# Eight kept gates, sums in PSUM and chunks by three in a two-layer graph kernel

### Which function is being tuned?

```python
# layer 0, per batch b; EPS = 1e-12
Ws = 0.5 * (W + jnp.swapaxes(W, -1, -2))      # W is adj
A = jax.nn.sigmoid(U @ U.T)                   # the gates, the same for all batches
K = Ws * A[None, :, :]
deg = jnp.maximum(K.sum(axis=-1), EPS)
d = jax.lax.rsqrt(deg)
K = K * d[:, :, None] * d[:, None, :]
y0 = w_scale * jnp.einsum('bnm,bmc->bnc', K, x)
x = layernorm(x + y0)
# layer 1, applied with the same adj
support = jnp.einsum('bnf,fo->bno', x, weight)
out = jnp.einsum('bmn,bmo->bno', adj, support) + bias
return layernorm(x + out)
```

### What was edited?

In batch 0 the sigmoids of eight chunks (all 512 wide) go to a buffer `kept` in SBUF; in later batches the matmul and the sigmoid of these chunks are left out. For these chunks, in all batches, VectorE writes the sum into the turned PSUM bank and multiplies that by the kept gate into the rows. Turned blocks and gates each have three banks in place of two (the third ones are `ps_c` and `ps_v`, which also hold the column sums and turned results), so that the column sums now wait for all forty sums. VectorE and the window's plan take the chunks as one alone and then by three; in batch 0's build TensorE still goes by two. BEHIND spreads the same 17 pieces over 14 groups. The loops of all engines are written out.

```diff
--- before.py
+++ after.py
@@ -35,7 +35,8 @@
 LEAD = 7
 
 
-BEHIND = (1, 0, 0, 1, 1, 1, 1, 1, 1, 1, 1, 1, 1, 1, 1, 1, 1, 1, 1, 0)
+KEPT = (4, 10, 13, 16, 19, 22, 25, 28)
+BEHIND = (1, 0, 1, 1, 1, 2, 1, 1, 2, 1, 1, 2, 2, 1)
 NEXT_BY = (1, 2, 2)
 STORE_AT = 2
 BY_ONES = 2
@@ -81,13 +82,19 @@
     return out
 
 
+def chunk_groups(chunks):
+
+    return [[0]] + [list(range(c, c + 3)) for c in range(1, len(chunks), 3)]
+
+
 def window_plan(T, chunks):
 
     n = IN_MIX + LEAD
+    groups = chunk_groups(chunks)
     plan = [("piece", IN_MIX), ("piece", IN_MIX + 1), ("turn", 0)] + [("piece", k) for k in range(IN_MIX + 2, n)]
-    for c in range(0, len(chunks), 2):
-        plan += [("chunk", c), ("chunk", c + 1), ("gate", c), ("gate", c + 1)]
-        for _ in range(BEHIND[c // 2]):
+    for group, behind in zip(groups, BEHIND):
+        plan += [("chunk", c) for c in group] + [("gate", c) for c in group]
+        for _ in range(behind):
             plan.append(("piece", n))
             n += 1
     return plan, n
@@ -110,6 +117,12 @@
     NP = len(pieces)
     ONES_FROM = T - BY_ONES
     SUMMED = sum(1 for j, g, _ in chunks if 0 < j < ONES_FROM and CHUNK * g < j)
+    passing = [c for c in range(NCH) if c not in KEPT]
+
+    def gates_by(b, c):
+
+        return c + 1 if b == 0 else NCH + len(passing) * (b - 1) + sum(1 for k in passing if k <= c)
+
     first_of_row = {}
     for c, (j, _, _) in enumerate(chunks):
         first_of_row.setdefault(j, c)
@@ -146,6 +159,7 @@
         kt_more = sb("kt_more", [P, KT - 2, CW])
         kt = [shared[:, T * C:T * C + CW], shared[:, T * C + CW:T * C + 2 * CW],
               kt_more[:, 0, :], kt_more[:, 1, :]]
+        kept = sb("kept", [P, len(KEPT), CW])
         yt = sb("yt", [P, 2, CW])
         ut = sb("ut", [P, G // 2, CW])
         sums = sb("sums", [P, CW])
@@ -236,6 +250,9 @@
 
             return a.rearrange("q (p t) -> q p t", t=T)
 
+        turn_banks = [ps_t[:, 0, :], ps_t[:, 1, :], ps_c[:, :]]
+        gate_banks = [ps_a[:, 0, :], ps_a[:, 1, :], ps_v[:, :]]
+
         def by_tile(ps):
 
             return ps[:, :, :].rearrange("p b n -> p (b n)").bitcast(BF16).rearrange("q (t p) -> q p t", t=T)
@@ -301,7 +318,7 @@
             sp.dma_start(xs[:, 0], x_tiles[0]).then_inc(x_in[0], 16)
             behind_the_mix(0, 0, 0, spread_before=False)
             behind_the_spread(0, 0, 0, spread_before=False)
-            with sp.Fori(0, B // 2 - 1) as t:
+            for t in range(B // 2 - 1):
                 behind_the_mix(2 * t + 1, t, 1)
                 behind_the_spread(2 * t + 1, t, 1)
                 behind_the_mix(2 * t + 2, t + 1, 0)
@@ -338,7 +355,7 @@
 
             column_sums(0, 0)
             column_sums(1, 1)
-            with pool.Fori(0, B // 2 - 1) as t:
+            for t in range(B // 2 - 1):
                 column_sums(2 * t + 2, 0)
                 column_sums(2 * t + 3, 1)
 
@@ -348,32 +365,39 @@
 
                 j, g, blocks = chunks[c]
                 w = P * len(blocks)
-                buf = c % 2
+                bank = turn_banks[c % 3]
                 if first_of_row[j] == c:
                     pe.wait_ge(adj_in[place(j, par)], loads(j, b, t, 1))
-                if c >= 2:
-                    pe.wait_ge(sum_done, NCH * b + c - 1)
+                if c - 3 in KEPT:
+                    pe.wait_ge(k_done, NCH * b + c - 2)
+                elif c >= 3:
+                    pe.wait_ge(sum_done, NCH * b + c - 2)
                 for k, i in enumerate(blocks):
-                    last = pe.transpose(ps_t[:, buf, k * P:(k + 1) * P],
+                    last = pe.transpose(bank[:, k * P:(k + 1) * P],
                                         rows[:, place(i, par), j * P:(j + 1) * P], ident[:, :])
                 last.then_inc(flip_ready, 1)
 
             def gate_chunk(b, c):
 
+                if b > 0 and c in KEPT:
+                    return
                 j, g, blocks = chunks[c]
                 w = P * len(blocks)
-                if c < 2:
-                    if not (isinstance(b, int) and b == 0):
+                if c >= 3:
+                    pe.wait_ge(k_done, NCH * b + c - 2)
+                elif not (isinstance(b, int) and b == 0):
+                    if c < 2:
                         pe.wait_ge(y_out, G * b)
-                else:
-                    pe.wait_ge(k_done, NCH * b + c - 1)
-                pe.matmul(ps_a[:, c % 2, 0:w], u_left[:, j * P:(j + 1) * P], u_right[:, g * CW:g * CW + w],
+                    else:
+                        pe.wait_ge(n0_step, N0_STEPS * (G * b - 1) + Y_READ)
+                pe.matmul(gate_banks[c % 3][:, 0:w], u_left[:, j * P:(j + 1) * P], u_right[:, g * CW:g * CW + w],
                           start=True, stop=True).then_inc(gate_ready, 1)
 
             def column_sums(b, par, j):
 
                 if j == ONES_FROM:
                     pe.wait_ge(acc_step, SUMMED * (b + 1))
+                    pe.wait_ge(sum_done, NCH * (b + 1))
                     for g in range(G):
                         pe.matmul(ps_c[32 * g:32 * g + 32, :], ones[:, :], shared[:, g * CW:(g + 1) * CW],
                                   start=True, stop=False, skip_group_check=True)
@@ -388,6 +412,7 @@
 
             def turn_sums(b):
                 pe.wait_ge(col_out, b + 1)
+                pe.wait_ge(k_done, NCH * (b + 1))
                 if not (isinstance(b, int) and b == 0):
                     pe.wait_ge(n0_step, N0_STEPS * G * b)
                 for k in range(CHUNK):
@@ -531,7 +556,7 @@
             close_build(0, 0)
             mix_batch(0, 0, 0, False)
             window(0, 0, 0)
-            with pe.Fori(0, B // 2 - 1) as t:
+            for t in range(B // 2 - 1):
                 mix_batch(2 * t + 1, t, 1, True)
                 window(2 * t + 1, t, 1)
                 mix_batch(2 * t + 2, t + 1, 0, True)
@@ -555,8 +580,11 @@
             def gates(b, spread):
                 for c, (j, g, blocks) in enumerate(chunks):
                     w = P * len(blocks)
-                    act.wait_ge(gate_ready, NCH * b + c + 1)
-                    act.activation(ps_a[:, c % 2, 0:w], ps_a[:, c % 2, 0:w], ACT.Sigmoid).then_inc(gate_done, 1)
+                    if b > 0 and c in KEPT:
+                        continue
+                    act.wait_ge(gate_ready, gates_by(b, c))
+                    to = kept[:, KEPT.index(c), :] if c in KEPT else gate_banks[c % 3][:, 0:w]
+                    act.activation(to, gate_banks[c % 3][:, 0:w], ACT.Sigmoid).then_inc(gate_done, 1)
                     if c == CLEAR_AT and spread:
                         clear_sums()
 
@@ -622,7 +650,7 @@
             mix_batch(0, False)
             build(1)
             spread_out(0)
-            with act.Fori(0, B // 2 - 1) as t:
+            for t in range(B // 2 - 1):
                 mix_batch(2 * t + 1, True)
                 build(2 * t + 2)
                 spread_out(2 * t + 1)
@@ -653,22 +681,25 @@
                     w = P * len(blocks)
                     k = rows[:, place(j, par), g * CW:g * CW + w]
                     dve.wait_ge(flip_ready, NCH * b + c + 1)
-                    dve.tensor_tensor(k, k, ps_t[:, c % 2, 0:w], ALU.add).then_inc(sum_done, 1)
+                    both = turn_banks[c % 3][:, 0:w]
+                    dve.tensor_tensor(both if c in KEPT else k, k, both, ALU.add).then_inc(sum_done, 1)
 
                 def multiply(c):
                     j, g, blocks = chunks[c]
                     w = P * len(blocks)
                     k = rows[:, place(j, par), g * CW:g * CW + w]
-                    dve.wait_ge(gate_done, NCH * b + c + 1)
+                    if b == 0 or c not in KEPT:
+                        dve.wait_ge(gate_done, gates_by(b, c))
                     dve.wait_ge(sum_done, NCH * b + c + 1)
-                    dve.scalar_tensor_tensor(k, k, 1.0, ps_a[:, c % 2, 0:w], ALU.mult, ALU.mult,
+                    left, gate = (turn_banks[c % 3][:, 0:w], kept[:, KEPT.index(c), :]) if c in KEPT else (k, gate_banks[c % 3][:, 0:w])
+                    dve.scalar_tensor_tensor(k, left, 1.0, gate, ALU.mult, ALU.mult,
                                              accum_out=row_sums[:, j, g:g + 1]).then_inc(k_done, 1)
 
-                for c in range(0, NCH, 2):
-                    add(c)
-                    add(c + 1)
-                    multiply(c)
-                    multiply(c + 1)
+                for group in chunk_groups(chunks):
+                    for c in group:
+                        add(c)
+                    for c in group:
+                        multiply(c)
 
             def degrees(b, t, par):
                 base = DEG_STEPS * b
@@ -807,7 +838,7 @@
             mix_batch(0, 0, False)
             build(1, 1)
             degrees(1, 0, 1)
-            with dve.Fori(0, B // 2 - 1) as t:
+            for t in range(B // 2 - 1):
                 mix_batch(2 * t + 1, 1, True)
                 build(2 * t + 2, 0)
```

### What does the profiler show before the change?

How to read it: one execution, slowest core, us unless ns; L and a number is a source line. 1 busy time by engine, 2 the same in 40 slices (tenths; PEclk the granted TensorE clock), 3 DMA queues, 4 the chain that set the end, 5 groups by cost and what they waited for, 6 DMA issues and landing times.

```text
span 976.0 us, 17773 instructions
## 1 busy us (share of the span) xinstructions
PE 914.9 (94%) x5114; PEld 422.9 (43%) x5152; DVE 668.3 (68%) x2017; ACT 349.0 (36%) x694; POOL 240.2 (25%) x230
## 2 busy tenths in 40 slices
PE   4779999999999999999999999999999999999985
PEld 3434444444443544445444444434444354444521
DVE  5964389674996559764696829956498655977425
ACT  4423434332442434334343333424243243433400
POOL 1820047000650008200281004700065000820000
PEclk8989999999999999999999999999999999999998
DMA  8934796477845787467964679647784578733810
GB/s 342 390 159 118 214 341 234 173 205 240 329 155 212 218 304 261 125 229 209 362 227 163 205 239 336 218 178 200 251 322 152 218 222 307 251 105 96 249 45 21
DMA packets 98244, 215.34 MB, mean 221 GB/s; under 512 B 40672, under 2 KB 53088, under 8 KB 81760
## 3 DMA queue, kind: packets, MB, share of 16 engines
q1 hardware_dynamic: 97696, 214.07, 64.5%
q10 hardware_dynamic: 448, 0.07, 0.0%
HBM read 209.91 MB, written 4.19 MB: 219 GB/s over the span
## 4 chain that ended last, share of the span: by engine, by line
PE 82%; DVE 11%; issue 3%; DMA 2%; ACT 1%; SPq 0%; another core or an unknown queue 0%; DVEq 0%
PE ps_a L431 26%; PE ps_o L466 18%; PE ps_t L406 13%; PE ps_t L357 12%; PE ps_a L370 5%; PE ps_v L453 2%; DMA rows<-in_adj 2%; PE ps_o L478 2%; DVE rows L664 2%; DVE rows L656 1%; PE ps_c L383 1%; PE ps_o L485 1%; PE ps_c L378 1%; DVE shared L697 1%; ACT ps_a L559 1%
## 5 line engine op out<-in xcount | busy, mean ns | idle before, releaser
L336 POOL TENSOR_TENSOR shared<-shared,rows 128x512 f32<-128x512 f32 (+2 forms) x224 | 239.5, 1069 | 620.4 <-DVE rows L664 604.6
L466 PE MATMUL ps_o<-rows,xs 128*64 128x512 f32 x1024 | 258.4, 609 | 4.3 <-DVE xs L730 3.3
L559 ACT ACTIVATE ps_a<-ps_a 128x512 f32<-128x512 f32 (+2 forms) x320 | 152.3, 516 | 247.3 <-PE ps_a L370 211.7
L656 DVE TENSOR_TENSOR rows<-rows,ps_t 128x512 f32<-128x512 f32 (+2 forms) x320 | 179.6, 602 | 9.2 <-PE ps_t L357 6.6
L664 DVE SCALAR_TENSOR_TENSOR rows<-rows,ps_a 128x512 f32<-128x512 f32 (+2 forms) x320 | 182.1, 603 | 3.0 <-ACT ps_a L559 1.4
L357 PE MATMUL ps_t<-ident,rows 128*128 128x128 f32 x1088 | 159.7, 286 | 22.5 <-DVE rows L656 16.1
L357 PEld LDWEIGHTS ps_t<-ident,rows 128*128 128x128 f32 x1088 | 119.0, 143 | 136.8 <-DVE rows L656 106.8
L431 PE MATMUL ps_a<-rows,shared 128*64 128x512 f32 (+3 forms) x704 | 168.2, 514 | 6.8 <-DVE shared L697 4.6
L406 PEld LDWEIGHTS ps_t<-ident,rows 128*128 128x128 f32 x960 | 103.9, 141 | 101.2 <-issue 55.6
L406 PE MATMUL ps_t<-ident,rows 128*128 128x128 f32 x960 | 144.4, 282 | 0.0
L719 DVE TENSOR_TENSOR square<-ps_v,d_out 128x256 f32<-128x256 f32 x32 | 13.5, 423 | 165.5 <-PE ps_v L453 165.5
(11 more groups left out here) (78 smaller groups left out, 504.0 us busy)
## 6 DMA issues: line engine op xcount, KB each, us to landing
rows<-in_adj SPq DMA_DIRECT2D x128, 1024.0 KB, 6.9
rows<-in_adj SPq DMA_DIRECT2D x224, 256.0 KB, 5.3
rows<-in_adj SPq DMA_DIRECT2D x32, 192.0 KB, 3.3
xs<-in_x SPq DMA_DIRECT2D x8, 512.0 KB, 6.8
rows<-in_adj SPq DMA_DIRECT2D x32, 128.0 KB, 2.5
out<-xs SPq DMA_DIRECT2D x7, 512.0 KB, 4.8
rows<-in_adj SPq DMA_DIRECT2D x32, 64.0 KB, 2.0
out<-xs SPq DMA_DIRECT2D x2, 256.0 KB, 2.6
```

The lines of the kernel that those rows point to most:

```text
L336: pool.tensor_tensor(acc, acc, rows[:, place(j, par), g * CW:g * CW + w], ALU.add).then_inc(acc_step, 1)
L466: last = pe.matmul(ps_o[C * q:C * q + C, h, :], xs[:, par, m, :], rows[:, place(m, par), g * CW:(g + 1) * CW], start=(m == spread_order[0] ...
L559: act.activation(ps_a[:, c % 2, 0:w], ps_a[:, c % 2, 0:w], ACT.Sigmoid).then_inc(gate_done, 1)
L656: dve.tensor_tensor(k, k, ps_t[:, c % 2, 0:w], ALU.add).then_inc(sum_done, 1)
```

### What were the times without the change?

| | us |
|---|---|
| median of three runs | 975.99 (973.36 to 976.98) |
| the profiled execution's own time | 977.85 |
| its span | 976.0 |
| TensorE matmul busy | 914.9 (94%) |
| VectorE busy | 668.3 (68%) |
| ScalarE busy | 349.0 (36%) |
| GpSimd busy | 240.2 (25%) |
| mean granted TensorE clock | 0.983 of full speed |

### What was expected?

VectorE was taken to pace the build of the next batch's forty chunks, with TensorE nearly full too. 976.0 - 4.2 (banks, gates) - 2.5 (loop) + 1.2 (column sums) + 1.0 (batch 0) = 971.5 us, range 961 to 981.

### Faster or slower?

The kernel now needs 6.8% more time.

The changed kernel takes 1041.69 us (1038.88 to 1043.55) against 974.67 us beside it: ratio 1.0683, interval 1.0647 to 1.0719, 67 us slower.

A forecast was written before the change was run, and what follows sets the result against it.

The forecast's parts named there:

- No more pieces are moved into the stretch (17 before and after): Where the next batch's forty chunks are built: 17 pieces before and after, so most of TensorE's freed 16.5 us becomes idle time.
- Batch 0 by pairs on TensorE and by threes on VectorE: In batch 0's build: the differing group sizes, and some transposes waiting for a kept product, cost about 1 us.
- The removed matmuls are worth almost nothing, because VectorE paces the build: Builds from batch 1 on: eight of forty gate matmuls go, 16.5 us of TensorE, mostly becoming idle time as VectorE sets the pace.
- Three banks and freer gates: In seven builds: 0.6 of VectorE's 0.9 us idle before sums and products comes back, 4.2 us gained.
- The column sums wait for all forty sums: At the column sums, eight times: a wait of about 0.15 us each, 1.2 us lost.
- Writing out the loop: At the loop's two inner boundaries: TensorE's bubbles of 1.7 and 0.8 us go, 2.5 us gained.
- The rival, dearer sums in PSUM and late instructions: 64 PSUM sums each 0.1 us dearer, instructions 2 us late in three loop passes: 984 us; chance of slower 0.14.

### Why was the prediction wrong?

It forecast 971.5 us, and the kernel took 1041.7. The main cause of the loss is the new list of the pieces: it puts the layer-1 pieces that free the buffers of adj's rows one or two groups later, so that the next batch's last rows (11, 12, 13 and 15 in one build) come too late for the chunks that need them. TensorE waited 41.0 us for adj in place of 3.7, and behind the longest wait of the build that was looked at the granted clock fell to half, so that its matmuls took longer too. With only that list set back to the old pace the changed kernel took 995.1 us, 46.6 less (31.1 us of the waits gone, 19.5 us less busy time for the same matmuls); with only the list made late the old kernel took 1049.0 us, 73 more.

Step by step:

- **"No more pieces are moved into the stretch (17 before and after)", and so their places do not matter. This step failed.** The sum of work was right (VectorE 43.9 and 44.1 us busy in a build) and the order was left out. A piece is also what releases a load: from issue to use it was 6.3 us for the last row before. The load needs about 4.8 us (4.75 for this row in the changed kernel, a median of 4.9 for the last three rows before), a margin of some 1.5 us. The new list left 1.4 us from issue to use, so TensorE stood for 3.35 us. I read VectorE as the pace of the stretch, which it was, and did not ask how far the next limit lay behind it.
- **Batch 0 by pairs on TensorE and by threes on VectorE, put at 1 us.** The mechanism was right, the size was not: with TensorE by threes too, the kernel took 8.0 us less. TensorE's wait of 1.4 to 1.9 us came eight times, and VectorE waited 0.8 to 1.9 us for a gate behind it five times.
- **Not seen: the first group is one chunk alone.** TensorE now turns three chunks ahead of the second gate, and the last of them needs the bank that the first chunk's sum sets free. So the second gate is formed only after that sum, and ScalarE's 1.9 us clearing, placed behind the second sigmoid, moved from idle time into the way of the third sigmoid. With the clearing behind the first sigmoid the kernel took 16.0 us less: VectorE's 2.0 us of waiting in each of seven builds went, and the granted clock no longer fell there.
- **The removed matmuls are worth almost nothing, because VectorE paces the build.** Right in the size: with those three things mended, eight kept gates took 971.1 us and none kept 969.0 us, though TensorE was busy 18 us less with them. The reason is shown only in part: a kept chunk also holds its turned bank until its product, TensorE waits 22.3 us for products in all, and the two effects were not run apart.
- **Three banks and freer gates, put at 4.2 us.** About right, and not from the kept gates: with no gate kept, the kernel with three banks, groups of three, and its pieces and clearing early took 3.1 us less than the kernel before with its loop written out.
- **The column sums wait for all forty sums, put at 1.2 us in eight batches.** One wait of 1.3 us shows, in batch 0.
- **Writing out the loop, put at 2.5 us.** Right in kind, 1.3 us short: alone it made the old kernel 3.8 us faster (ratio 0.9966, 0.9952 to 0.9981), and the bubbles at its boundaries went (TensorE 18.04 and 18.97 us busy in 20 before, 19.92 and 19.93 with it).
- **The rival, dearer sums in PSUM and late instructions.** Neither showed: 692 ns against 682, and the longer program was faster. The slower side came from a mechanism I had not named.

Put together: +46.6 us (list), +8.0 (batch 0), +16.0 (clearing) = 70.6, each measured with those ahead of it mended (the last two were not run alone); what is left of the change is -5.1 us (971.1 against 976.2 beside it), of which the loop's part, measured on the old kernel, is 3.8. These are differences along one chain of runs, so that they add up to the whole by themselves; the sum, 65.5, is not 67 only because the kernel before took 976.2 us beside these runs and 974.7 beside the changed one. The mended kernel still waits 12.5 us for adj; whether pieces still earlier would win that was not tried.

### What carries over to other kernels?

Work that is used as filling between the steps of a paced stretch may also free buffers: before moving it, find for each piece the load that it releases and compare the time from issue to first use with what the load takes. The engine that is full tells what limits now; it is the margin of the next wait, here about 1.5 us, that tells what a reordering may cost. Look at the granted clock behind each new wait too: here the slower matmuls were 19.5 us beside 31.1 us of waiting. When groups are resized, look again at everything that is placed by count: a clearing behind sigmoid 1, a second engine still going by two, and a bank that is held for one step longer.

### What did the runs show of the hardware that was not expected?

- A sum of 128x512 float32 on VectorE, with one input in SBUF and one in PSUM, took 692 ns into PSUM (mean of eight) and 682 ns into SBUF (mean of thirteen).
- A load of 1 MB (one row tile of adj) landed 4.8 to 4.9 us after its issue, in the median, late in the two builds, and 6.9 to 7.1 us over the whole runs.
- The two inner boundaries of a loop over all engines left TensorE idle for 1.96 and 1.03 us in 20; with the loop written out it was 0.08 and 0.07 us.
- TensorE's granted clock fell to half behind an idle gap of 3.35 us (0.50 from 552 to 554 us), and also at the start of a build, where TensorE had done two short gate matmuls in 2.5 us (0.50 from 514 to 516 us). Behind a gap of 1.53 us it stayed at 1.00. So a late load can cost more than its wait.
